# Self-attention: a new order of scores, transposes and weighting on TensorE, ScalarE and VectorE

## The diff under test

The order of the instructions of the three engines in the self-attention is rewritten. The amount of matmuls, copies, exponentials and loads stays, as do the buffers and the sync engine's program. Weighting is now split by round (five calls in place of three), and a loop turn of TensorE holds the last transposes of step n, rounds 1 to 4 of its weighting, the scores of step n+2, four rounds of transposes of step n+1, and the first round of its weighting. ScalarE and VectorE follow in the order of those rounds, with guards in place of hand-written first and last steps.

```diff
@@ tensor
-            def weigh(n, c):
-                if n < 0:
+            def weigh(n, r):
+                if not 0 <= n < STEPS:
                     return
-                for k, (_, _, s) in enumerate(heads(n)):
+                m = ROUNDS * n + r
+                c, ks = ROUND_OF[r]
+                if r == 0 and n >= 1:
+                    pe.wait_ge(attn_stored, n)
+                pe.wait_ge(pt_ready, m + 1)
+                for k in ks:
+                    s = heads(n)[k][2]
                     if c == 0:
                         pe.wait_ge(v_loaded[s], 16 * (n // 2 + 1))
...
-            for u in range(3):
-                scores(0, u)
-            scores(1, 0)
-            for n in range(STEPS):
-                scores(n + 1, 1)
-                turn(n, 0, [0])
-                turn(n, 0, [1])
-                weigh(n - 1, 2)
-                scores(n + 1, 2)
-                weigh(n, 0)
-                turn(n, 1, [0])
-                turn(n, 1, [1])
+            for n in range(-2, STEPS):
+                turn(n, 4)
+                weigh(n, 1)
+                weigh(n, 2)
                 scores(n + 2, 0)
-                weigh(n, 1)
-                turn(n, 2, [0, 1])
-            weigh(STEPS - 1, 2)
+                turn(n + 1, 0)
+                turn(n + 1, 1)
+                scores(n + 2, 1)
+                weigh(n, 3)
+                weigh(n, 4)
+                turn(n + 1, 2)
+                scores(n + 2, 2)
+                turn(n + 1, 3)
+                weigh(n + 1, 0)
@@ scalar
-            for u in range(3):
-                exponents(0, u)
-            for n in range(STEPS):
-                exponents(n + 1, 0)
-                round_turned(5 * n)
-                store(n - 1)
-                round_turned(5 * n + 1)
-                exponents(n + 1, 1)
-                round_turned(5 * n + 2)
-                round_turned(5 * n + 3)
-                exponents(n + 1, 2)
-                round_turned(5 * n + 4)
-            store(STEPS - 1)
+            for n in range(-2, STEPS):
+                round_turned(n, 4)
+                round_turned(n + 1, 0)
+                round_turned(n + 1, 1)
+                exponents(n + 2, 0)
+                store(n)
+                round_turned(n + 1, 2)
+                exponents(n + 2, 1)
+                round_turned(n + 1, 3)
+                exponents(n + 2, 2)
@@ vector
-            for u in range(3):
-                maxima(0, u)
-            maxima(1, 0)
-            for n in range(STEPS):
-                maxima(n + 1, 1)
-                rest_of_turned(5 * n)
-                rest_of_turned(5 * n + 1)
-                maxima(n + 1, 2)
-                rest_of_turned(5 * n + 2)
-                maxima(n + 2, 0)
-                rest_of_turned(5 * n + 3)
-                rest_of_turned(5 * n + 4)
+            for n in range(-3, STEPS):
+                maxima(n + 2, 1)
+                rest_of_turned(n + 1, 1)
+                rest_of_turned(n + 1, 2)
+                maxima(n + 2, 2)
+                rest_of_turned(n + 1, 3)
+                maxima(n + 3, 0)
+                rest_of_turned(n + 1, 4)
+                rest_of_turned(n + 2, 0)
```

More of the change, by code:

```diff
@@ L452, in heads @@
             return [(2 * (n % PAIRS) + k, (2 * n + k) % 8, (2 * n + k) % 4) for k in range(2)]
-        def bank_of(k, c):
-            return 2 * c + k if c < 2 else 4
+        ROUND_OF = ((0, (0,)), (0, (1,)), (1, (0,)), (1, (1,)), (2, (0, 1)))
+        ROUNDS = len(ROUND_OF)
         @block.sync
@@ L535, in scores @@
             def scores(n, u):
-                if n >= STEPS:
+                if not 0 <= n < STEPS:
                     return
@@ L550, in scores, with turn @@
                 last.then_inc(scored, 1)
-            def turn(n, c, ks):
-                if c == 0:
+            def turn(n, r):
+                if not 0 <= n < STEPS:
+                    return
+                if r == 0:
                     pe.wait_ge(exped, 3 * n + 3)
-                m = 5 * n + bank_of(ks[0], c)
+                m = ROUNDS * n + r
                 if m >= 3:
                     pe.wait_ge(pt_ready, m - 2)
+                c, ks = ROUND_OF[r]
                 for k in ks:
@@ L578, in weigh @@
                             last = pe.matmul(o_ps[:, P * j:], v_st[s][:, j, :], pt[:, m % 4, c0:c1],
-                                             start=c == 0 and k == 0 and pt is pt_hi,
-                                             stop=c == 2 and k == 1 and pt is pt_lo)
-                if c == 2:
+                                             start=r == 0 and pt is pt_hi,
+                                             stop=r == ROUNDS - 1 and k == 1 and pt is pt_lo)
+                if r == ROUNDS - 1:
                     last.then_inc(weighed, 1)
@@ L610, in exponents @@
                 if u == 0 and n >= 2:
-                    act.wait_ge(turned, 5 * (n - 1))
+                    act.wait_ge(turned, ROUNDS * (n - 1))
                 for k in range(2):
@@ L619, in exponents, with round_turned @@
                 last.then_inc(exped, 1)
-            def round_turned(m):
+            def round_turned(n, r):
+                if not 0 <= n < STEPS:
+                    return
+                m = ROUNDS * n + r
                 act.wait_ge(turned, m + 1)
@@ L662, in maxima, with rest_of_turned @@
                 last.then_inc(maxed, 1)
-            def rest_of_turned(m):
+            def rest_of_turned(n, r):
+                if not 0 <= n < STEPS:
+                    return
+                m = ROUNDS * n + r
                 dve.wait_ge(pt_rounded, m + 1)
```

## What the kernel has to compute

```python
attn = jnp.einsum('bhnd,bhmd->bhnm', q, k) * scale
rel = jnp.einsum('ni,hij,mj->hnm', M, rel_bias, M)
attn = attn + rel[None]
mask = jnp.triu(jnp.ones((Nx, Nx), dtype=bool), k=1)
attn = jnp.where(mask, -jnp.inf, attn)
attn = jax.nn.softmax(attn, axis=-1)
out = jnp.einsum('bhnm,bhmd->bhnd', attn, v)
```

## Where the time went without the edit

| what | value |
|---|---|
| device time, median of 3 runs | 2859.33 us (2859.01 to 2864.02) |
| the profiled execution: its time and its span | 2863.82 us, 2862.0 us |
| busy in the whole span: PE, DVE, ACT | 92%, 69%, 56% |
| mean granted clock of TensorE | 0.962 |
| first score product of the self-attention, first matmul of the stage behind it | 113.53 us, 442.17 us |

### Profiler output for the unedited kernel

One profiled execution on the slowest core, in us unless ns is written; L12 is line 12 of the kernel. 1 busy time (PEld: TensorE's weight loads), 2 busy tenths in 40 slices (PEclk: granted clock), 3 DMA queues, 4 the chain that ended last, 5 costly groups with the idle time before them and its releaser, 6 DMA issues. The chain is left out here.

```text
span 2862.0 us, 50044 instructions
## 1 busy us (share of the span) xinstructions
PE 2619.1 (92%) x17664; PEld 2340.1 (82%) x17664; DVE 1970.0 (69%) x3680; ACT 1603.2 (56%) x3011; POOL 132.6 (5%) x153
## 2 busy tenths in 40 slices
PE   6477777899999998999899989998999999999976
PEld 4466666599879987998799879987998899889975
DVE  6366668577667766776677667766776677677776
ACT  4366662366646664656465646655565556556644
POOL 0450003000000000000000000000000000000003
PEclk9699998799999999999999999999999999999997
DMA  5563322400110011001100110012001100110000
GB/s 178 161 167 80 76 52 70 175 16 22 53 67 23 15 60 61 23 15 60 62 22 15 60 68 16 15 60 68 16 15 60 68 16 15 60 62 22 9 12 30
DMA packets 94930, 153.36 MB, mean 54 GB/s; under 512 B 48400, under 2 KB 62096, under 8 KB 93680
## 3 DMA queue, kind: packets, MB, share of 16 engines
q1 hardware_dynamic: 90176, 137.48, 15.2%
q0 software_dynamic: 3200, 12.59, 1.3%
q10 hardware_dynamic: 1328, 0.39, 0.1%
HBM read 123.02 MB, written 23.20 MB: 51 GB/s over the span
## 5 line engine op out<-in xcount | busy, mean ns | idle before, releaser
L1293 ACT CAST pt_hi<-xt_ps 128x512 fp32r<-128x512 f32 x1024 | 591.7, 585 | 578.3 <-PE xt_ps L1263 560.8
L1359 DVE TENSOR_TENSOR pt_lo<-xt_ps,pt_hi 128x512 fp32r<-128x512 f32 x1024 | 705.2, 689 | 275.4 <-ACT pt_hi L1293 271.9
L1348 DVE TENSOR_SCALAR_CACHE_REDUCE xprobs<-xs_ps 128x1024 f32<-128x1024 f32 x512 | 626.7, 1224 | 188.5 <-PE xs_ps L1212 183.4
L1274 PE MATMUL xo_ps<-pt_hi,v_hi 128*128 128x256 f32 x2048 | 649.5, 317 | 1.3 <-DVE pt_lo L1359 1.3
L1299 ACT ACTIVATE xprobs<-xprobs,xneg_max 128x1024 f32<-128x1024 f32 x512 | 591.4, 1155 | 23.6 <-DVE xneg_max L1354 23.6
L1263 PE MATMUL xt_ps<-ident,xprobs 128*128 128x128 f32 x4096 | 604.1, 272 | 0.0
L1274 PE MATMUL xo_ps<-pt_lo,v_hi 128*128 128x256 f32 x2048 | 577.6, 282 | 0.0
L1274 PE MATMUL xo_ps<-pt_hi,v_lo 128*128 128x256 f32 x2048 | 576.0, 281 | 0.0
L1263 PEld LDWEIGHTS xt_ps<-ident,xprobs 128*128 128x128 f32 x4096 | 485.1, 140 | 60.7 <-issue 6.9
L1274 PEld LDWEIGHTS xo_ps<-pt_hi,v_hi 128*128 128x128 f32 x2048 | 388.8, 190 | 4.0 <-DVE pt_lo L1359 1.3
L1274 PEld LDWEIGHTS xo_ps<-pt_lo,v_hi 128*128 128x128 f32 x2048 | 389.4, 190 | 1.9
(11 more groups left out here) (203 smaller groups left out, 2864.7 us busy)
## 6 DMA issues: line engine op xcount, KB each, us to landing
blocks<-ctx_split SPq DMA_DIRECT2D x68, 768.0 KB, 5.8
xq<-x_split SPq DMA_DIRECT2D x64, 512.0 KB, 3.3
q_st<-rel_split SPq DMA_DIRECT2D x64, 128.0 KB, 2.6
q_st<-q_split SPq DMA_DIRECT2D x192, 32.0 KB, 2.1
k_st<-k_split SPq DMA_DIRECT2D x192, 32.0 KB, 1.9
ctx_split<-ctx_out POOLq DMA_DIRECT2D x8, 768.0 KB, 4.2
v_st<-v_split SPq DMA_DIRECT2D x64, 64.0 KB, 2.3
x_split<-xq_out SPq DMA_DIRECT2D x8, 512.0 KB, 4.8
```

Source lines behind the costliest of these rows:

```text
L1274: last = pe.matmul(o_ps[:, 0:GQ], v[:, vs], pt[:, c % 3, GQ * j:GQ * (j + 1)], start=c == 0 and j == 0 and m == 0, stop=c == PIECES - 1 an ...
L1293: act.copy(pt_hi[:, c % 3, :], t_ps[:, c % 3, :]).then_inc(t_rounded, 1)
L1348: dve.tensor_scalar(probs[:, par if kind == "A" else 1 - par, t, CHUNK * i:CHUNK * (i + 1)], s_ps[:, buf, :], LOGIT, None, ALU.mult, ALU.m ...
L1359: dve.tensor_tensor(pt_lo[:, c % 3, :], t_ps[:, c % 3, :], pt_hi[:, c % 3, :].bitcast(F32), ALU.subtract).then_inc(t_ready, 1)
```

## Expected

TensorE's waits for `spt_lo` bound the self-attention; once gone, the sync engine's load queue sets the pace. Some 27 steps save 35 us, the last five 13, together about 49: 2859 - 49 = 2810 us, range 2790 to 2829.

## Timing with the edit

New time over old: 0.986, so faster.

The new order takes 2822.72 us, a median of 4 runs (2819.89 to 2823.96), beside 2859.36 us of before: the ratio is 0.986, with a 95% interval from 0.9849 to 0.9872, so 36.6 us less. Of the range that was forecast, 2790 to 2829 us, the time lies in the upper part.

A forecast was written before the change was run, and what follows sets the result against it.

The forecast's parts named there:

- What bounded the order of before: Self-attention: no engine full; TensorE waits for `spt_lo`, 2.1 us a step, as weighting stands right behind its transposes; nearly all go.
- What came forward: Self-attention, sync engine: its queue of loads, 8.44 us of issue in a 9.82 us step, becomes the next limit.
- the queue's pace: Self-attention, sync engine's loads: about 8.5 us a step, so some 27 steps save 1.3 us each, 35 us.
- The last five steps: End of the self-attention, with few loads ahead: each step saves 2.1 to 3 us, 13 us together.
- TensorE's own floor: Self-attention: TensorE alone would allow 7.7 us a step, 67 us less over 32 steps.
- The strongest way to the other side: Self-attention: ScalarE's stores ahead of exponentials close a ring over three engines; 10.5 us a step, 2881 us; chance of slower 0.03.

## Review

### Why the prediction was right, and where a term of its sum was not

**The main cause.** The kernel gained 36.6 us because TensorE no longer waits for VectorE (5.0 us in place of 65.8), and it gained no more because the sync engine's queue of loads then sets the pace: 9.13 us a step, where TensorE does a step in 7.02 us once the queue is out of the way.

**What bounded the order of before.** The prediction said that no engine was full, and that TensorE waited because weighting stood right behind the transposes that feed it. This held. Before, TensorE waited 65.8 us for VectorE's rest of the rounding; in the new order 5.0 us. That the distance does it was tested: with the weighting of three of the five rounds moved back towards their transposes and everything else of the new order kept (and fewer loads in both), the time rises by 52 us, from 2799.31 to 2851.65 us, and this wait returns to 63.6 us.

**What came forward.** The prediction said that the sync engine's queue of loads, 8.44 us of issue in a step of 9.82, would become the limit before TensorE does. This held: with the query and key loads left out after the first four steps the new order takes 2767.08 us, 93 us less than before; with them it saves 36.6 us. In the new order TensorE waits 37.7 us for values that stand in this queue behind a step's other loads, and where it waits, the first weighting of a step follows the issue of its values by some 2.4 us. With 10 loads a step in place of 14, for the same bytes, the new order falls to 2799.31 us, with 16 it rises to 2841.09 us, and the same cut to 10 loads does nothing for the order of before (2865.27 against 2861.83 us).

**The term that was mis-sized: the queue's pace.** The prediction took about 8.5 us a step and 35 us for 27 steps. That pace came from one clean stretch of issues. From the third load of values to the 29th, 26 steps, the new order took 237.3 us (138.13 to 375.47), which is 9.13 us a step. Clean steps did take 8.49 us; the 16.6 us above that are stalls in the queue, of 0.2 to 1.6 us each, that the clean stretch did not have. Before, 21 of the 22 loads of values from 185 us on had idle time of the queue ahead of them, which took such stalls up.

What this was worth is read on TensorE, by the matmul that begins the weighting of the first step and of the 28th, before and after:

```profile
125.75 0.68 PE L578 MATMUL o_ps<-spt_hi,v_st 128*128 128x512 f32 x1
...
395.70 0.47 PE L578 MATMUL o_ps<-spt_hi,v_st 128*128 128x512 f32 x1 [0.55 <-DVE spt_lo L666]
```

```profile
126.11 0.48 PE L582 MATMUL o_ps<-spt_hi,v_st 128*128 128x512 f32 x1
...
368.82 0.47 PE L582 MATMUL o_ps<-spt_hi,v_st 128*128 128x512 f32 x1 [1.31 <-DMA v_st<-v_split]
```

These 27 steps took 269.95 us before and 242.71 us after, 27.2 us less where 35 were forecast. The stalls alone would have cost more, some 16 us; two things that the sum did not have gave about half of that back. The steps of before took 9.82 us only where the clock did not fall: three of them took 11.2 us, and the mean from the third step on was 10.0 us. And the first two steps of the new order, whose values are loaded ahead, took 7.24 us each. That these offsets lay on this side is luck.

**The last five steps were nearly right.** The prediction had 13 us for them. From the 28th weighting to the first matmul of the next stage, before took 46.5 us (395.70 to 442.17) and after 34.4 us (368.82 to 403.2), 12.1 us less. With 0.4 us lost ahead of the first weighting (126.11 against 125.75), 27.2 + 12.1 - 0.4 is 39.0 us to rounding, the gain of the profiled executions in this stage. The forecast of about 49 us (its two terms add up to 48) was too large by the first term.

**TensorE's own floor, also mis-sized.** The prediction read 7.7 us of work a step from the busy time before. In the run without the query and key loads, TensorE does a step in 7.02 us. The busy time depends on the waits: for nearly the same matmuls (1638, 1638 and 1642) it went from 249.36 us before to 235.41 in the new order and to 223.24 without those loads, and a matmul of 384 columns that took 0.44 us behind a wait took 0.39 us without one. The ends of matmuls are modelled in this profile; that they overlap the next matmul only where one follows at once is the likely reason, and it was not tested. The Trainium skill, "Perfetto Trace Analysis", in "Identifying the Most-Contended Engine", calls matmul busy time a poor measure of how close TensorE is to its limit, because pipelined matmuls look smaller in the trace. The three numbers agree that it is a poor measure; here, though, it read the need too large, 7.7 us against 7.02. This did not change the result, since the queue came first.

**The strongest way to the other side** was a ring: stores ahead of exponentials ahead of the next transposes, up to 10.5 us a step. It did not arise: without the query and key loads, in the stretch from 243 to 283 us, the same order runs with TensorE busy for 40.00 us of 40.

### What to carry to other kernels

Before a reorder that removes waits, list for each queue, also the one that only issues DMAs, what a step needs of it: the next limit is the largest of these sums, not the busiest engine. Take a queue's pace over many steps and not from a clean stretch, since stalls that hide in spare time cost in full once the queue is the limit. Here the next step would be fewer, larger loads: 10 in place of 14 a step took a further 23 us off.

### What the runs showed of the hardware

- **Issue time of a DMA goes little by its size.** On the sync engine a load of 32 KB took a median of 0.42 us to issue, two such loads made one of 64 KB 0.62 us, and the bias rows of a head, 128 KB, 0.50 us, while the DMA engines' mean share in the stretch from 243 to 283 us was 0.39. Half of the bias rows, 64 KB, took 0.42 us: the loads were paid by the piece more than by the byte.
- **Stalls of the queue lay beside fetches of instructions, but a fetch alone did not make one.** In the new order, seven packets of instructions of 16 KB each moved from 203 to 363 us, and each lay within 0.2 us of a group of loads that took 0.8 to 1.6 us longer than usual; one is a group of three key loads that took 2.64 us in place of 1.35. One stall of 0.86 us in that time had no such packet beside it. In the order of before with 10 loads a step, seven such packets moved in the same time, and no load took over 0.8 us; four of them lay beside loads. Which engine's instructions these were, the profile does not show, and no run took the fetches away, so the cause of the stalls stays open. The Trainium skill, "Runtime: NRT & Kernel Launch", in "Instruction fetch mechanics", tells that instructions are refilled in blocks of 16 KiB over a DMA queue, and that the cost is mostly hidden. The size agrees; if the stalls are theirs, they were hidden before and no longer in a queue without spare time.

The instructions' queue in the new order from 306.5 to 310 us: packets, MB, share of 16 engines.

```profile
q8 instruction: 1, 0.02, 2.3%
```

- **TensorE's granted clock fell around long waits, and also without them.** In the new order TensorE waited 7.27 us for values, up to 183.09 us, and in the two 4 us stretches from 179 to 187 us the clock was at the lower of its two levels, 1.2 GHz (0.50 of full speed); over 335 to 339 us, behind a wait of 2.63 us, it was 0.58. Before, no wait of TensorE in the stage was longer than 1.0 us, and the clock still fell three times from 140 us on, as over 299 to 303 us, to 0.66; each time a step took 11.2 us in place of 9.82. So what makes the clock fall stays open here. In the stage it was 0.94 on average in the new order, beside 0.98 before and 0.99 in the run without the query and key loads. What the lower clock cost the new order was not measured by itself.

The first row is of before, the second of the new order; the clock is the third figure from the right.

```profile
299.00:303.00 4.00, 3.49 (x18) 3.49 (x19) 1.19 (x3) 1.75 (x3) 0.00 (x0) 0.66 0.27 75
```

```profile
335.00:339.00 4.00, 4.00 (x19) 3.61 (x19) 0.92 (x1) 0.85 (x2) 0.00 (x0) 0.58 0.37 102
```
